# Layer normalisations as two passes of row operations on VectorE, and another order of the last turns

### Which function is being tuned?

```python
def layernorm(x, g, b):
    m = jnp.mean(x, axis=-1, keepdims=True)
    v = jnp.var(x, axis=-1, keepdims=True)
    return (x - m) * jax.lax.rsqrt(v + EPS) * g + b
...
h = layernorm(x.reshape(b, t, j * 3), ln0_g, ln0_b).reshape(b, t, j, 3)
h = jax.nn.relu(conv2d(h, conv1_w, conv1_b, ((2, 2), (1, 1))))
h = layernorm(h.reshape(b, t, j * 3), ln0_g, ln0_b).reshape(b, t, j, 3)
h = jax.nn.relu(conv2d(h, conv2_w, conv2_b, ((2, 2), (0, 0))))
h = layernorm(h.reshape(b, t, j * 2), ln1_g, ln1_b).reshape(b, t, j, 2)
h = jax.nn.relu(conv2d(h, conv3_w, conv3_b, ((2, 2), (0, 0))))
...
res = layernorm(res, ln1_g, ln1_b)
return res @ out_w + out_b
...
h = jnp.concatenate([h, txt], axis=1)
h = h + _L0_attn_ref(_layernorm(h, axis=-1), ...)
h = h + _L0_ffn_ref(_layernorm(h, axis=-1), ...)     # 16 experts, the 2 best of each token
```

### What does the change do?

Normalisation: `norm_shift` and `scale_rows` are gone. The shift is now minus the mean alone, made beside the variance. `norm_gains` runs one pass per row of (x + shift) * gain, then, once the inverse root is there, one pass per row of (that * inverse deviation) + offset, both on VectorE. The input of the normalisation is no longer overwritten.

Late turns: the first part of the chunk's closing in turn 17 goes from the middle of the turn to its end, and ScalarE's root for it into the next turn; the plan lets the buffer of that chunk be gathered into again accordingly later. The product of counts and the taking of offsets in turn 16 come one place later. The load of the last group's rows comes earlier in ScalarE's queue, and the filler products before the last group's first expert step are 40 instead of 64.

```diff
-                    closed_at[c] = (t, 2 * pos if t < NG + 2 else 1 if pos == 0 else 4)
+                    closed_at[c] = (t, 2 * pos if t <= NG else 1 if pos == 0 else 4)
...
+                dve.tensor_scalar(shift[:, k, :], spread[k][:, :, 0], -0.5, None, ALU.mult)
...
-            def norm_shift(k, i):
-
+            def norm_gains(k, i, full_free, full_count):
+
+                wait(dve, full_free, full_count)
+                dve.wait_ge(variance_ready[k], i + 1)
+                for b in range(GB):
+                    last = dve.scalar_tensor_tensor(full_of(k)[:, :, b], source(k, b), shift[:, k, b:b + 1], columns(gam[k][:, :], k), ALU.add, ALU.mult)
+                c.link(last)
                 dve.wait_ge(inv_dev_ready[k], i + 1)
-                dve.scalar_tensor_tensor(shift[:, k, :], spread[k][:, :, 0], -0.5, rstd[k][:, :], ALU.mult, ALU.mult).then_inc(shift_ready[k], 1)
-
-            def norm_gains(k, i, full_free, full_count):
-                dve.wait_ge(shifted[k], i + 1)
-                wait(dve, full_free, full_count)
-                c.link(dve.tensor_tensor(full_of(k), whole(k), gains(k, gam), ALU.mult))
-                dve.tensor_tensor(full_of(k), full_of(k), gains(k, bet), ALU.add).then_inc(norm_ready[k], 1)
+                for b in range(GB):
+                    last = dve.scalar_tensor_tensor(full_of(k)[:, :, b], full_of(k)[:, :, b], rstd[k][:, b:b + 1], columns(bet[k][:, :], k), ALU.mult, ALU.add)
+                last.then_inc(norm_ready[k], 1)
...
-                if (t, 1) in CLOSE and t < NG + 2:
+                if (t, 1) in CLOSE and t <= NG:
                     close_first(CLOSE[t, 1])
...
                 for s in routed_at(t, True):
-                    take_offsets(s)
+                    if t > NG:
+                        take_offsets(s)
...
-                if on(t - 1):
-                    norm_shift(3, t - 1)
+                for s in routed_at(t, True):
+                    if t == NG:
+                        take_offsets(s)
...
-                if (t, 1) in CLOSE and t >= NG + 2:
+                if (t, 1) in CLOSE and t > NG:
                     close_first(CLOSE[t, 1])
...
-            def scale_rows(k, i):
-
-                act.wait_ge(shift_ready[k], i + 1)
-                for b in range(GB):
-                    last = act.activation(source(k, b), source(k, b), ACT.Identity, bias=shift[:, k, b:b + 1], scale=rstd[k][:, b:b + 1])
-                last.then_inc(shifted[k], 1)
...
-                if on(t - 1):
-                    scale_rows(2, t - 1)
                 evict(t, 2)
+                if (t - 1, 1) in CLOSE and (t - 1, 1) not in FINISH and t - 1 > NG:
+                    close_root(CLOSE[t - 1, 1])
...
                 if on(t - 3) and t >= NG:
                     save(act, t - 3)
+                    if t == NG + 2:
+                        load_segment(act, SEGS[-1])
...
-                        keep_busy(64)
+                        keep_busy(40)
...
                 for s in routed_at(t, True):
-                    count(s)
+                    if t > NG:
+                        count(s)
                 if on(t - 2):
                     for n in range(2):
                         scores(t - 2, n)
                 expert_steps(t, 10)
+                for s in routed_at(t, True):
+                    if t == NG:
+                        count(s)
```

More of the change, by code:

```diff
@@ L352, in build @@
         out_inv_dev_ready = sem("out_inv_dev_ready")
-        shift_ready = [sem(f"shift_ready{k}") for k in range(4)]
-        shifted = [sem(f"shifted{k}") for k in range(4)]
         norm_ready = [sem(f"full_ready{k}") for k in range(4)]
@@ L434, in columns @@
             return t.rearrange("p (w j) -> p w j", w=COLS[k])
[L436 to L444, removed]
         SEQ = (("c10", 0, relu_done[1], 3, 1), ("m0",), ("turned", 2, turned_result_copied, 1, 1),
@@ L456, in build @@
                ("v", 2, values_ready, 1, 1), ("q", 2, queries_ready, 1, 1), ("o", 2, act_step_done, 0, 0), ("c20", 0, relu_done[2], 2, 1), ("m9",), ("ct_last",),
-               ("sc0", 2, masked_scores_ready, 4, 1), ("sc1", 2, masked_scores_ready, 4, 2), ("m10",),
+               ("sc0", 2, masked_scores_ready, 4, 1), ("sc1", 2, masked_scores_ready, 4, 2), ("m10",), ("ct_16",),
                ("sc2", 2, masked_scores_ready, 4, 3), ("sc3", 2, masked_scores_ready, 4, 4),
@@ L487, in build @@
                             place("step", k, turned_tile_copied, x_ + 1)
-                elif name in ("ct", "ct_last"):
-                    for s in routed_at(t, name == "ct_last"):
-                        place("ct", s.no, offsets_read, s.no + 1)
+                elif name in ("ct", "ct_last", "ct_16"):
+                    for s in routed_at(t, name != "ct"):
+                        if name == "ct" or (name == "ct_16") == (t == NG):
+                            place("ct", s.no, offsets_read, s.no + 1)
                 else:
@@ L998, in _ @@
             norm_stats(0, 0, x_loaded, 16)
-            norm_shift(0, 0)
             norm_gains(0, 0, None, 0)
@@ L1010, in _ @@
                     exponent(t - 3)
-                if on(t - 1):
-                    norm_shift(2, t - 1)
                 if on(t - 3):
@@ L1042, in _ @@
                     normed(t - 2)
-                if on(t):
-                    norm_shift(1, t)
                 bias_results(t, 5)
@@ L1060, in _ @@
                     scans(t - 2)
-                if on(t + 1):
-                    norm_shift(0, t + 1)
                 bias_results(t, 7)
@@ L1287, in _ @@
             root(0, 0)
-            scale_rows(0, 0)
             high(0, 0, conv_done[1], 0)
@@ L1337, in _ @@
                 evict(t, 5)
-                if on(t):
-                    scale_rows(1, t)
                 if on(t - 1):
@@ L1366, in _ @@
                 for s in routed_at(t, True):
-                    load_segment(act, s)
-                if on(t + 1):
-                    scale_rows(0, t + 1)
+                    if t < NG + 2:
+                        load_segment(act, s)
                 if on(t - 2):
@@ L1386, in _ @@
                     root(3, t - 1)
-                if on(t - 1):
-                    scale_rows(3, t - 1)
                 if on(t):
@@ L1399, in _ @@
                     values(t - 2)
-                if (t, 1) in CLOSE and t >= NG + 2:
+                if (t, 1) in CLOSE and (t, 1) in FINISH:
                     close_root(CLOSE[t, 1])
```

### Where does the old version spend its time?

How to read it: one execution, slowest core, us unless ns; L and a number is a source line. 1 busy time by engine, 2 the same in 40 slices (tenths; PEclk the granted TensorE clock), 3 DMA queues, 4 the chain that set the end, 5 groups by cost and what they waited for, 6 DMA issues and landing times. The chain is left out here.

```text
span 1999.5 us, 33589 instructions
## 1 busy us (share of the span) xinstructions
PE 1714.4 (86%) x10080; PEld 986.3 (49%) x10080; DVE 1413.2 (71%) x3240; ACT 1221.9 (61%) x2741; POOL 914.3 (46%) x876
## 2 busy tenths in 40 slices
PE   4689899899999999999999999999999977585840
PEld 1234444455555555555555555555555555353530
DVE  3444868868697978888888888888887872744134
ACT  2345675868685858586867776777766646342220
POOL 2000001523655555464737373737373747066764
PEclk9899999999999999999999999999998968686875
DMA  5000010325455544454545455445444645375631
GB/s 175 16 19 20 1 49 3 92 82 146 125 146 134 142 134 136 130 145 117 162 110 160 118 144 134 139 132 145 123 139 131 170 130 170 104 204 140 181 97 50
DMA packets 308437, 234.62 MB, mean 117 GB/s; under 512 B 98272, under 2 KB 290656, under 8 KB 308128
## 3 DMA queue, kind: packets, MB, share of 16 engines
q1 hardware_dynamic: 259528, 191.34, 33.9%
q0 software_dynamic: 26624, 26.93, 5.5%
q10 hardware_dynamic: 22104, 14.21, 2.6%
HBM read 169.67 MB, written 62.66 MB: 116 GB/s over the span
## 5 line engine op out<-in xcount | busy, mean ns | idle before, releaser
L1514 PE MATMUL conv_bank<-act,w_hi 128*128 128x512 f16 x2400 | 730.1, 386 | 51.4 <-DVE act L778 51.4
L1462 POOL DMA_INDIRECT xs_dram<-rows,slot x416 | 476.3, 1145 | 594.5 <-DVE slot L950 469.2
L1479 POOL DMA_INDIRECT got<-es_dram,slot x390 | 397.3, 1019 | 464.1 <-DMA es_dram<-o_tile 341.3
L1514 PE MATMUL conv_bank<-act,w_lo 128*128 128x512 f16 x1200 | 462.6, 385 | 0.0
L1514 PEld LDWEIGHTS conv_bank<-act,w_hi 128*128 128x128 f16 x2400 | 233.6, 99 | 341.9 <-issue 75.3
L1514 PEld LDWEIGHTS conv_bank<-act,w_lo 128*128 128x128 f16 x1200 | 118.0, 98 | 149.2 <-issue 6.7
L1277 ACT ACTIVATE hid<-double,expert 128x128 f32<-128x128 f32 x584 | 166.6, 380 | 0.0
L1630 PE MATMUL double<-expert,hid 128*128 128x64 f32 x1168 | 154.6, 277 | 0.6 <-ACT hid L1277 0.5
L1630 PEld LDWEIGHTS double<-expert,hid 128*128 128x128 f32 x1168 | 148.7, 199 | 3.3 <-ACT hid L1277 1.2
L1273 ACT ACTIVATE xT<-double 128x256 f32<-128x256 f32 x176 | 66.9, 380 | 128.6 <-PE double L1630 118.0
L1128 ACT ACTIVATE x_room<-x_room,shift,rstd 128x192 f32<-128x192 f32 x256 | 128.7, 599 | 6.7 <-DVE shift L765 6.7
(11 more groups left out here) (262 smaller groups left out, 3176.9 us busy)
## 6 DMA issues: line engine op xcount, KB each, us to landing
expert<-in_experts SPq DMA_DIRECT2D x560, 128.5 KB
x_tile<-xs_dram SPq DMA_DIRECT2D x176, 128.0 KB
es_dram<-o_tile SPq DMA_DIRECT2D x176, 128.0 KB
x_room<-in_x SPq DMA_DIRECT2D x16, 768.0 KB, 4.6
stream<-tok_dram SPq DMA_DIRECT2D x16, 768.0 KB
tok_dram<-tm SPq DMA_DIRECT2D x13, 576.0 KB
xs_dram<-rows,slot POOLq DMA_INDIRECT x416
got<-es_dram,slot POOLq DMA_INDIRECT x390
```

The source lines that it names most:

```text
L1462: pool.indirect_dma_start(xs_dram[s.no % XR], bass.IndirectOffsetOnAxis(ap=slot[0:p, s.no % GR, m, col:col + 1], axis=0), rows[0:p, rows_a ...
L1479: pool.indirect_dma_start(got[BUFFER[c]][0:p, col - first, m, :], None, es_dram[s.no % ER][0:s.slots * QR], bass.IndirectOffsetOnAxis(ap=s ...
L1514: mm = pe.matmul(dst, wt[k][:, o:o + T], src[:, half, w_in, :, kh:kh + J], start=(n == 0), stop=(n == last_n))
```

### How long did it take before?

| | before |
|---|---|
| median of 3 runs | 2002.2 us (2001.1 to 2004.66) |
| profiled execution | 2001.24 us, span 1999.5 us |
| mean granted TensorE clock | 0.928 |
| TensorE busy | 1714.4 us (86%) |
| VectorE busy | 1413.2 us (71%) |
| ScalarE busy | 1221.9 us (61%) |
| GpSimd busy | 914.3 us (46%) |
| row scalings on ScalarE, L1128 | 256 at 599 ns (192 columns) and 256 at 498 ns (128), 230.9 us |
| gain and offset on VectorE, 1536 elements | 32 x 2006 ns and 32 x 1758 ns |
| gain and offset on VectorE, 1024 elements | 32 x 1230 ns and 32 x 1228 ns |

### What was predicted before the run?

The prediction took TensorE to set the pace in the even part, busy 1153 of 1200 us. From 2002 us it took 18 (gaps), 14 (filling) and 6 (late turns), giving 1964 us, 8 times in 10 between 1940 and 1990.

### Faster or slower?

Slower: a run takes 0.72% more time than it did.

| | before | after |
|---|---|---|
| median | 2002.8 us (2000.8 to 2004.7, 6 runs) | 2017.9 us (2011.4 to 2022.8, 6 runs) |
| profiled execution | 2001.24 us, span 1999.5 us | 2022.83 us, span 2021.1 us |
| mean granted TensorE clock | 0.928 | 0.901 |
| TensorE busy | 1714.4 us | 1746.9 us |
| VectorE busy | 1413.2 us | 1530.4 us |

The kernel became slower: ratio 1.0072, 95% interval 1.0051 to 1.0093. Its runs also spread over 11.4 us, where those of before spread over 3.8 us; the fastest run (2011.4 us) has a mean granted clock of 0.907, the two slowest (2022.0 and 2022.8 us) 0.902 and 0.901.

The account below looks back on a forecast made before the run.

Parts of the forecast that it names:

- 18 us of its gaps: Even part of the run: with ScalarE relieved of row scalings, 18 of TensorE's 47 us of gaps would close.
- The price of a row operation: VectorE's normalisations: eight row operations at 1.64 us (128 columns) or 2.18 us (192), adding 2.8 us per turn.
- one wait of 3.28 us: VectorE's wait for ScalarE's scaling, 3.28 us in the one shown, would go and stand against the extra row work.
- even or shorter: VectorE's queue: 2.8 us more work per turn against the removed 3.28 us wait, so no longer than before.
- the filling of the chain: Start of the run: each normalisation's chain loses 3 to 4 us; five convolutions waited 51.4 us for it; gain 14 us.
- forecast 6 us: Late turns: of TensorE's 41 us in waits with no named releaser, 6 us would be gained, an estimate.
- The way to the other side: Turn 17: the moved close delays 26 gathers, 33 us outweighing a gain of 15 elsewhere: 2020 us; slower overall had chance 0.12.

### Why was the prediction wrong?

The prediction said 1964 us (1940 to 1990); measured are 2017.9 us, slower by 0.7% and not faster. "Even turns" are ten turns that are alike, from about 440 to 1480 us before; normalisations 0 and 3 are those of the next group's input and of the convolutions' result, 1 and 2 those between the convolutions. Point by point, with the runs that show it:

- **Main cause.** The row operations are dearer for VectorE by 1.9 us per normalisation, and in the even turns VectorE's queue sets the pace. Two of the four normalisations gave nothing back: numbers 0 and 3 had not waited for ScalarE's scaling in any even turn. With row operations for these two alone the kernel took 2041.2 us, with none of them 1991.6 us, both with the new order of the late turns. With row operations for the other two (numbers 1 and 2), which had waited 3.0 and 3.3 us per turn, it took 1954.2 us. The change did both: +49.6 and -37.4 us. Added to the time with none, that is 2003.8 us, near the time of before; what made the kernel slower than that is TensorE's low clock: with filler products on TensorE, which bring the clock back, the changed kernel took 1999.4 us.
- **Who sets the pace.** The prediction took TensorE for the limit, since it was busy 1153 of 1200 us, and counted on 18 us of its gaps to close once ScalarE was relieved, with VectorE's time as free. That step failed. In the ten even turns TensorE's gaps went from 36.5 to 39.6 us: it waited less for ScalarE (22.2 us from 440 to 1440 us instead of 29.9) and 13.4 us for VectorE's score masks instead. With 3.0 us less work on VectorE the even turn went from 103.9 to 102.1 us; with 4.2 us more it went to 108.2 us or a little more, one for one. An engine that is busy 96% can still be paced by one that is busy 83%, if the second one's rest consists of round trips to a third: VectorE's waits for ScalarE were 13.4 us of each settled turn.
- **The price of a row operation.** It was taken from the statistics operations, 1.64 and 2.18 us for eight. The passes with a scalar per row and a second tensor took 2.19 and 2.72 us (3.15 where the input is read with a stride). So the extra work was 7.6 us per turn and not 2.8. The Trainium skill, "VectorE: DVE Perf Modes", section "The TRN2 errata", says that small operations pay a fixed cost each time, and gives (N + 151) / 0.96 ns for one addition of N elements, 1757 ns for 1536 and 1224 ns for 1024; the trace agrees for the whole passes (1758 and 1228 ns). The fixed part of a row operation in a run, worked out from 274 and 340 ns at 128 and 192 columns, is an estimate of 0.14 us, paid 64 times a turn.
- **The waits given back.** The prediction named one wait of 3.28 us and set it against the pooled extra work of all four normalisations. It never asked which of the four had a wait; the timeline of before shows it, as two of the four multiplications by the gain begin without one. Two waits went, 6.3 us per turn, against 7.6 us of extra work, so VectorE's queue became longer and not "even or shorter".
- **The clock.** The prediction had no term for it. TensorE now waits 1.7 us for the score masks, where it had not waited, and 0.9 to 1.4 us plus 0.8 us near the start of six of the ten turns, where it had waited 0.4 us. Behind these waits, with one exception, its clock falls to 1.2 GHz for some 6 us, up to 9: 0.96 granted over the even turns against 1.00. The fall behind the masks costs nothing, since turns with it alone take 105.1 us; the fall near the start of the turn makes a product 3.0 to 4.6 us late, for whose root VectorE then waits 2.2 to 3.8 us, and the turn is 107.3 to 109.0 us. The two halves of the change add up to a turn of 104.9 us, the change has 106.6 us in the mean, and with ten filler products in the two gaps it was 105.0 us in most turns, 1999.4 us in total. So the clock costs about 1.5 us per turn and 18.5 us in all, net of the fillers. The fillers also change the order in which result banks are taken, whose part was not tried.
- **The ends of the run.** Up to the first mark, at about 180 us, the run gained 9.8 us (forecast 14 us for the filling of the chain), but 8.9 us of it were gone three turns later, so the term gave 0.9 us. The late order was worth 9.3 us behind the last mark with the old normalisations and 7.3 us with the new (forecast 6 us). The number is about right, the reason isn't shown: TensorE's late waits with no named releaser went from 41.0 to 11.0 us, but those for expert rows from 13.5 to 26.8 us, and one of 12.2 us for VectorE is new. Which of its parts gives the gain wasn't tried.
- **The way to the other side** that the prediction named, gathers that start a gap later, did not happen: the late turns became shorter. That its 2020 us lie near the 2017.9 us measured is luck.

In sum, from 2002.8 us: about -11 us for the late order (-9 against the runs of before beside it), -37 us for normalisations 1 and 2, +50 us for 0 and 3, and 14 us more when both are together, about what the fillers take back: 2018 us. Of the 50 us, too, some 6 come with the low clock.

### What carries over to other kernels?

Before work is moved from one engine to another, look up for each instance what its consumer waits for: the move pays where there is a wait to remove and costs where there is none, and a mean over all instances hides both. The engine that is busiest is not always the one that sets the pace; add or take a few microseconds on the suspected engine and see whether the turn follows. A new wait of TensorE can cost more than its length, because the clock may fall behind it; whether that costs time depends on what waits for the products that run slowly. Where something does, filler products in the gap can be worth more than they take.

### What did the runs show of the hardware?

- Eight operations in a run on 128 columns took 1.64 us as statistics and 2.19 us as scalar-tensor-tensor with a scalar per partition; on 192 columns 2.18 and 2.72 us. A price read from one kind of operation does not hold for another of the same size. Why they differ was not looked into.
- One wait of 1.69 us on TensorE, 0.65 us of another and 1.9 us of small products between them were followed by 6 us at the lower clock. Two waits of 0.87 and 0.78 us with 1.1 us of products between them were too. Settled turns of before had waits of 1.52 and 0.85 us with 1.7 us of products between them, and no fall. So the length of a single wait does not tell whether the clock falls; what does was not found here.
